# The tail of a fused attention and expert kernel, rearranged as one pipeline over token tiles

## The edit

- **Last step** (`last_step`, written out for each engine). `small_stats` moves to the end of step c = 1 of the last group, `small_scales` and the new `masks` to the end of step c = 2. W_base is loaded whole (4 DMAs of 1 MB) into the dead part of `hid` (chunks 0 and 1) and split into chunks 2 and 3 of it: 8 pieces of 1024 columns and one of A (`WF_PIECES` = 9). Pieces 0 to 3 and A are split in the last step, pieces 5 to 8 by ScalarE at its end and by VectorE one in each of the first four tiles. The maximum of a half tile (8 of them a chunk) becomes one reduction over 4096 elements a chunk. `rescale_out(3, 0)` goes from VectorE to ScalarE. The session mask on `ws` (128x2048) moves from VectorE to GpSimd.
- **Scales per chunk.** `x1_max(c)`, a GpSimd reduction and `chunk_factors(c)`: four times a chain of 15 small operations.
- **One loop.** i = 0 to 3: `hidden2` in halves, `sources(i-1)`, from i = 2 `route_and_lora(i-2)`, with the 32 `out_quantum` and turns 8 to 15 between; i = 4, 5 with turns 16 to 23; i = 6 to 17 with the base layer of tile j = i-6 and turns 24 to 31; then base tiles 12 to 15. The router runs once a chunk (4 times, a quarter of the size, an Exp each), the gates are turned tile by tile.
- **Banks and buffers.** The hidden layer has two banks (`pj`), sources two (`cx`), base two (`sa`, `sbk`), turns behind k = 8 only `ex`; router, LoRA (two halves) and gates share one bank. The bias is added to x1 ahead of the base sum (`x1_bias`, 1024 wide), so one VectorE operation is left behind each base half tile. `source_lo` becomes a scalar_tensor_tensor, since the scale of the sources now is applied there and in `source_hi`.

```diff
-WB_PIECES = 2 * KT
-A_PIECES = 2
+WF_PIECES = 9
+A_PIECE = 4
...
-        base_bank = [cx[0], cx[1], sa, ex]
-        gate_bank = [sbk, pj[0]]
-        h_bank = [[cx[0], cx[1]], [pj[0], pj[1]]]
+        h_bank = [pj[0], pj[1]]
+        src_bank = [cx[0], cx[1]]
+        base_bank = [sa, sbk]
...
+            for half in range(2):                      # SyncE
+                projected(half)
+                for l in range(2):
+                    n0 = CH * half + 256 * l
+                    sp.dma_start(hid32[:, l, :, 256 * half:256 * (half + 1)],
+                                 w_base_t[:, n0:n0 + 256].rearrange("(k p) n -> p k n", p=P)).then_inc(wf_in[half], 16)
...
+            gp.tensor_tensor(ws, ws, cm_t.unsqueeze(2).broadcast_to([P, NT, HID]), ALU.mult).then_inc(S["wsess_masked"], 1)
...
+            def last_step(p4, out4):                   # VectorE, its end
...
+                pt_copy(p4, 1)
+                x1_add(7)
+                ctx_lo(p4, 0)
+                x1_max(0)
+                wf_lo(1)
+                ctx_lo(p4, 1)
+                chunk_factors(0)
+                add_out(out4, 7)
+                add_out(out4, 6)
+                small_operands()
+                dve.wait_ge(S["bias_done"], 1)
+                dve.tensor_copy(bias_t, ex[:, 0:B]).then_inc(S["bias_ready"], 1)
+                wf_lo(2)
+                wf_lo(3)
+                wf_lo(A_PIECE)
...
+            for m, turned in enumerate(((8, 9, 10), (11, 12, 13), (14, 15, None), (None, None, None))):   # VectorE
+                if m:
+                    source_bias(m - 1)
+                h2_lo(m, 0)
...
+                h2_lo(m, 1)
...
+                add_out(end4, 2 * m)
+                add_out(end4, 2 * m + 1)
+                wf_lo(A_PIECE + 1 + m)
+                if m == 2:
+                    x1_max(1)
+            chunk_factors(1)
...
+                if i == 5:
+                    route_ranks(0)
+                    x1_max(2)
+            for i in range(6, NT + 2):
+                j = i - 6
...
+                if j:
+                    base_add(2 * j - 1)
+                if j % CT == 0:
+                    route_gates(j // CT)
+                if i <= NT:
+                    source_bias(i - 1)
+                if i < NT:
+                    h2_lo(i, 0)
+                gate_lora(j)
+                if i <= NT:
+                    source_lo(i - 1)
+                x1_bias(j)
+                base_add(2 * j)
...
+            for m in range(CT):                        # ScalarE
+                gelu(m, 0)
+                rescale_pair(m, 0)
+                h2_hi(m, 0)
+                rescale_pair(m, 1)
+                if m:
+                    source_hi(m - 1)
+                gelu(m, 1)
+                rescale_pair(m, 2)
+                h2_hi(m, 1)
...
+            for i in range(6, NT + 2):                 # TensorE
...
+                if i < NT:
+                    hidden2(i, 0)
+                if i <= NT:
+                    sources(i - 1)
+                turn_gates(j)
+                base(2 * j)
+                add_lora(2 * j)
+                if i in (7, 8, 9, 10):
+                    turn(k)
+                if i < NT:
+                    hidden2(i, 1)
+                route_and_lora(i - 2)
+                if i in (7, 8, 9, 10):
+                    turn(k + 1)
+                base(2 * j + 1)
+                add_lora(2 * j + 1)
```

More of the change, by code:

```diff
@@ new lines, in wf_lo, with h2_lo @@
+            def wf_lo(z):
+                dve.wait_ge(S["wf_hi"], z + 1)
+                dve.scalar_tensor_tensor(out=wf_dst(z, 1), in0=wf_raw(z), scalar=wf_scale(z), in1=wf_dst(z, 0),
+                                         op0=ALU.mult, op1=ALU.subtract).then_inc(S["wf_split"], 1)
+            def h2_lo(i, th):
+                for e in range(2):
+                    n = 4 * i + 2 * th + e
+                    dve.wait_ge(S["h2_hi"], n + 1)
+                    t = slice(512 * th, 512 * th + 512)
+                    dve.scalar_tensor_tensor(out=h2[i % 2][:, 1, e, t], in0=g32[:, e, :], scalar=col(SH2 + i // CT),
+                                             in1=h2[i % 2][:, 0, e, t], op0=ALU.mult, op1=ALU.subtract).then_inc(S["h2_split"], 1)
@@ L1107, in _ @@
+            for j in range(NT - 4, NT):
+                base_add(2 * j - 1)
+                if j == NT - 4:
+                    route_gates(NC - 1)
+                gate_lora(j)
+                x1_bias(j)
+                base_add(2 * j)
+            base_add(2 * NT - 1)
         @block.scalar
@@ L1301, in step, with wf_hi @@
                 pieces(3)
+            def wf_hi(z):
+                half = int(z > A_PIECE)
+                if z == A_PIECE:
+                    act.wait_ge(S["wo_ready"], KT * NKV)
+                    act.wait_ge(S["a_in"], 16)
+                else:
+                    act.wait_ge(wf_in[half], 32)
+                    act.wait_ge(S["v_done"], NC * (NKV - 1) + 3 + half)
+                    for u in range(NU):
+                        act.wait_ge(u_done[u], KT * (NC * (NKV - 1) + 3 + half))
+                act.activation(wf_dst(z, 0), wf_raw(z), ACT.Copy, scale=wf_scale(z)).then_inc(S["wf_hi"], 1)
@@ L1518, in step @@
+            def step(p4, ahead, out4):
                 if ahead:
```

771 lines of the change are left out of this document (455 added, 316 removed).

## What the kernel has to compute

```python
x = x + attn(cond(x))          # per-sequence 64x64 mixing, then 4-bit-weight attention, 32 heads, 8 kv heads
# cond2: per-sequence 64 -> 128 layer over the channels, gelu, 128 -> 64 layer, masks
h = gelu(einsum('bct,bch->bht', xm, W_sess[ids]) + b_sess[ids]);  s = (einsum('bht,hs->bst', h, W2) + b2) * tmask
# ffn on s (2048 x 1024): dense base layer plus LoRA of 8 experts, rank 16, the best two gated
base = s @ W_base.T + b_base                       # 1024 x 1024
w = softmax over the top 2 of (s @ W_router.T)     # 8 logits a token
out = x + base + 2 * sum_e w_e * (s @ A_e.T) @ B_e.T
```

## Baseline

| | us |
|---|---|
| median of three runs | 1975.27 |
| the profiled execution's own time | 1964.11 |
| its span, first to last instruction | 1962.0 |
| PE busy | 1733.4 (88%) |
| DVE busy | 1629.2 (83%) |
| ACT busy | 1376.6 (70%) |
| POOL busy | 55.5 (3%) |

### Profiler output for the unedited kernel

The page is one execution under the profiler, slowest core; times in us unless marked ns, Lnnn a source line. Parts: engine busy times, 40 slices in busy tenths (PEclk is TensorE's granted clock), DMA queues, the critical chain, the costliest instruction groups (busy, mean ns, idle before and its releaser), DMA issues.

```text
span 1962.0 us, 38762 instructions
## 1 busy us (share of the span) xinstructions
PE 1733.4 (88%) x14306; PEld 948.8 (48%) x14306; DVE 1629.2 (83%) x2692; ACT 1376.6 (70%) x2339; POOL 55.5 (3%) x50
## 2 busy tenths in 40 slices
PE   4688989998998999899989988998999767779999
PEld 3434544544454445455545444454545455554444
DVE  6598999988998999889989998999999868993222
ACT  2568888887888898778888887988888436960000
POOL 0200000000000000000000000000000001320000
PEclk8799999999999999999999999999999989999999
DMA  6321011020102010201011020102020121110111
GB/s 207 98 69 41 24 54 45 2 74 5 45 1 77 3 44 2 77 3 45 23 55 31 16 60 19 45 1 77 1 64 15 44 106 62 40 45 33 50 48 43
DMA packets 118064, 87.68 MB, mean 45 GB/s; under 512 B 13404, under 2 KB 108004, under 8 KB 117860
## 3 DMA queue, kind: packets, MB, share of 16 engines
q1 hardware_dynamic: 117220, 84.83, 14.3%
q10 hardware_dynamic: 640, 0.13, 0.0%
HBM read 76.55 MB, written 8.39 MB: 43 GB/s over the span
## 4 chain that ended last, share of the span: by engine, by line
PE 44%; DVE 28%; issue 10%; DMA 10%; ACT 5%; SPq 3%; DVEq 0%; POOL 0%; ACTq 0%
PE pj L1428 6%; PE pj L1430 5%; PE cx L1750 4%; DVE y L795 3%; PE tp L1440 3%; PE sa L1495 3%; DMA work<-sv_d 3%; DMA wts<-qo_d 3%; PE sbk L1495 3%; PE sa L1497 3%; PE sbk L1497 3%; DVE work L714 2%; DVE work L716 2%; PE ex L1750 2%; PE sa L1750 2%
## 5 line engine op out<-in xcount | busy, mean ns | idle before, releaser
L1152 ACT ACTIVATE pj<-pj,ratio 128x512 f32<-128x512 f32 x741 | 490.3, 676 | 99.8 <-PE pj L1430 95.9
L1428 PE MATMUL pj<-hid,wts 128*128 128x512 f16 x1024 | 394.9, 386 | 21.8 <-ACT pj L1152 14.0
L1430 PE MATMUL pj<-hid,wts 128*128 128x512 f16 x1024 | 392.8, 384 | 0.0
L1161 ACT ACTIVATE sbk<-sbk,wts 128x512 f32<-128x512 f32 x384 | 256.5, 668 | 38.7 <-PE sbk L1497 36.6
L1161 ACT ACTIVATE sa<-sa,wts 128x512 f32<-128x512 f32 x353 | 237.7, 673 | 62.0 <-PE sa L1497 60.4
L1440 PEld LDWEIGHTS tp<-wts,hid 128*128 128x128 f16 x3072 | 180.1, 98 | 35.8 <-issue 10.3
L1440 PE MATMUL tp<-wts,hid 128*128 128x128 f16 x3072 | 192.4, 219 | 0.0
L1428 PEld LDWEIGHTS pj<-hid,wts 128*128 128x128 f16 x1024 | 100.2, 98 | 174.8 <-ACT pj L1152 64.7
L1152 ACT ACTIVATE ex<-ex,ratio 128x512 f32<-128x512 f32 x224 | 152.8, 682 | 16.2 <-PE ex L1430 15.9
L1428 PE MATMUL ex<-hid,wts 128*128 128x512 f16 x256 | 99.1, 387 | 43.6 <-ACT ex L1152 31.3
L1430 PEld LDWEIGHTS pj<-hid,wts 128*128 128x128 f16 x1024 | 101.1, 99 | 72.5 <-issue 3.0
(11 more groups left out here) (242 smaller groups left out, 3288.0 us busy)
## 6 DMA issues: line engine op xcount, KB each, us to landing
wts<-qo_d SPq DMA_DIRECT2D x64, 256.0 KB, 3.2
y<-x_d SPq DMA_DIRECT2D x7, 2048.0 KB, 7.9
wts<-qq_d SPq DMA_DIRECT2D x35, 256.0 KB, 3.1
int_even<-qq_d SPq DMA_DIRECT2D x29, 256.0 KB, 2.9
out_d<-y SPq DMA_DIRECT2D x12, 512.0 KB, 2.6
work<-qv_d SPq DMA_DIRECT2D x16, 256.0 KB, 6.9
work<-sv_d SPq DMA_DIRECT2D x16, 256.0 KB, 9.0
work<-wb_d SPq DMA_DIRECT2D x8, 512.0 KB, 4.5
```

The source lines that it names most:

```text
L1152: act.activation(unit_bank[u][:, :], unit_bank[u][:, :], ACT.Copy, scale=ratio[:, KT * u + j:KT * u + j + 1]).then_inc(u_scaled[u], 1)
L1161: act.activation(out_bank[t % 2][:, :], out_bank[t % 2][:, :], ACT.Copy, scale=o_ratio[:, REP * t + h:REP * t + h + 1]).then_inc(o_scaled[ ...
L1428: mm(bank[:, :], w_int[:, u, j, :], hid[:, 0, j, CH * c:CH * (c + 1)], start=j == 0, stop=False, skip_group_check=True)
L1430: mm(bank[:, :], w_int[:, u, j, :], hid[:, 1, j, CH * c:CH * (c + 1)], start=False, stop=True, skip_group_check=True).then_inc(u_done[u], 1)
```

## Measured

Run time went down by 1.2%.

| us | before | after |
|---|---|---|
| median of 4 runs each | 1974.96 (1968.48 to 1975.47) | 1949.1 (1948.51 to 1954.39) |
| profiled execution, own time | 1964.11 | 1948.51 |
| its span | 1962.0 | 1946.7 |
| PE, DVE, ACT, POOL busy | 1733.4, 1629.2, 1376.6, 55.5 | 1740.6, 1632.1, 1391.6, 62.1 |

The ratio is 0.9882, 95% interval 0.9856 to 0.9909: 25.9 us faster per launch (by the interval 18 to 28). Forecast were 31.5 us and a time of 1944; the range 1928 to 1965 holds the time. On a second chip the same kernel gave 1939.48 against 1962.59 (0.9891, 0.9866 to 0.9916).

What follows compares the result with a forecast made beforehand. The base loop was taken as TensorE-bound, with 64.7 us of PE idleness ahead. Terms: 1662.4 + 261.2 + 3 + 3.9 = 1930.5 against a span of 1962.0, 31.5 us less; median forecast 1944, range 1928 to 1965.

Steps and rivals of the forecast that it cites:

- inserts in steps 1 and 2: Statistics, scales and masks moved ahead of the last step: 2.3 + 1.7 = 4.0 us added, hardly absorbed by VectorE.
- last step up to the bias: Last step, set by VectorE's queue once its rescale goes to ScalarE: bias there 40.9 us into the step.
- tiles 0, 1, 2, 3: Tiles mixed with chunk 3's output matmuls, a loop through ScalarE's queue: 10.6, 12.3, 12.6, 16.6 us, sum 52.1.
- tiles 4, 5 and the router: Tiles 4 and 5, then VectorE's router ranks, chunk 2 maximum and gates before the first base half tile: 36.2 us.
- PE's part, with 3 of stalls: From the first base half tile on, TensorE's own work sets the time: 261.2 us plus 3 of stalls.
- end behind PE: After TensorE's end, last add and store: 3.9 us, where it was 4.6, since the bias is gone from there.
- A: Rival: the front part is shorter or hidden, 12 us less, 1932 us; chance 0.14.
- B: Rival: VectorE's queue and a slow clock make the front part 18 us longer, 1962 us; chance 0.17 with E.
- C: Rival: handoffs hold the merged loop, LoRA gates 2 us late in each of 12 tiles, 24 us, 1968; chance 0.07.
- D: Rival: gaps in the merged loop lower TensorE's clock, 53 us more at mean 0.83, 1997 us; chance 0.09.
- E: Rival: hidden and base work alternate without overlap in the merged loop, 19 us more, 1963; chance 0.17 with B.
- The first base matmul: Sign of being right: the base layer starts at 1655 to 1670 us; behind 1680 would speak for B.

Runs made afterwards that it cites:

- e0_after: The kernel after, unchanged, run again on a second chip: 1939.48 us against 1962.59 for the kernel before.
- e1_pool_order: The kernel after, with GpSimd's mask of tile 2 ahead of its reduction of chunk 1: 1935.53 us, ratio 0.9871 to the kernel before.
- e3_no_overlap: The kernel after, with all base work behind the last tile of the hidden loop: 1999.23 us, ratio 1.02 to the kernel before.
- e8_no_exp: The kernel after, with the router's Exp replaced by a copy: 1940.49 us, ratio 0.9874 to the kernel before.
- e4_max2_later: The kernel after, with the maximum of chunk 2 at the end of tile 6 and GpSimd's reductions of chunks 2 and 3 behind masks: 1933.12 us, ratio 0.9824.
- e6_all: The kernel after, with maxima of chunks 1 and 2 later, GpSimd's reductions reordered, tile 3's mask on VectorE, gates of tiles 13 to 15 earlier: 1922.28 us.

## Afterwards

### Why the prediction was right, and where it was off

The mechanism is the forecast one: part-idle stages laid under one that PE bounds. Its terms, from the start of the last step, against the profile of after:

| step of the prediction | forecast | measured |
|---|---|---|
| inserts in steps 1 and 2 | 2.3 + 1.7 | 3.5 + 1.7 (2.2 + 1.7 in `e0_after`) |
| last step up to the bias | 40.9 | 39.7 |
| tiles 0, 1, 2, 3 | 10.6, 12.3, 12.6, 16.6 | 10.7, 12.5, 13.6, 21.6 |
| tiles 4, 5 and the router | 36.2 | 33.9 |
| PE's part, with 3 of stalls | 264.2 | 270.5 |
| end behind PE | 3.9 | 3.8 |

From the start of the last step to the end before takes 432.8 us (1962.0 - 1529.24), after 406.3 and `e0_after` 405.1. With the inserts that is 21 and 24 us less, where 31.5 was forecast. The medians moved by 25.9 us on the first chip and 23.1 on the second; the first lies nearer the forecast than the tail alone does, since a median also takes in the head, and that is luck. Tiles 4 and 5 and the last step came 3.5 us under their terms and hide part of what others lack. (The loop of tiles 4 and 5 was summed as 9.6 to 9.8 us; its terms give 9.3 to 9.7.) Two terms were too small:

- **Tile 3, by 5.0 us.** The prediction counted the maximum of chunk 1 in DVE's queue, and the row is there, but not what GpSimd does between a reduction and a mask. `e1_pool_order` shows that this is the cause: with the mask ahead of the reduction tile 3 takes 6 us less. The kernel before gives a hint of it, but not the price of the way back. Behind the chain's reduction the next mask came 14.12 us later for another reason, which would hide it; at the very start of the span, far from the stretch that was read, a reduction follows a memset of GpSimd with 6.08 us of nothing between them (timeline of before):

```profile
0.70 1.80 POOL L495 MEMSET cb<- 128x2048 f32 x1 [0.29 <-POOLq L1827]
8.58 0.39 POOL L499 PARTITION_ALL_REDUCE top<-stat  x1 [6.08 <-issue]
...
1633.28 0.37 POOL L499 PARTITION_ALL_REDUCE top<-stat  x1 [93.37 <-DVE stat L1000]
1647.77 1.05 POOL L517 TENSOR_TENSOR pp<-pp,misc 128x512 f32<-128x512 f32 x1 [14.12 <-DVE pp L1030]
```

- **PE's part, by 6.3 us.** 2.1 are the first half tile at the lower clock level; 1.3 are 19 hidden halves of 1.06 instead of 0.99 us, where the loop of before ran its two banks side by side; 1.3 are gate turns of 0.30 us (1712.64 to 1712.94), priced at 0.22 from the earlier trace rows. The waits were forecast as 3 and are 2.4. The rest, some 2 us, has no row of its own.

The Trainium skill (GPSIMD Engine Reference, Instruction dispatch) says that the first call of a freshly loaded kernel of that engine pays about 6 us for its code, with no instruction visible in the profile. The way to a reduction agrees with it in size (5.96 us in `e1_pool_order`, 6.08 in before); that it is this loading, no run here shows. It does not speak of the way back, which is 7.08 here and is what held tile 3: the way there was hidden in 14.19 us in which GpSimd waited for the maximum. So the rule alone would not have given the term.

The Trainium skill (SBUF — State Buffer, Who interferes with whom) has a VectorE operation with two SBUF inputs, such as `h2_lo`, and a GpSimd one that reads SBUF, such as the mask, exclude each other. The pair of 2.55 us against 1.40 agrees. In the last step, where the prediction named it as 4 us, the mask of `ws` ends at 1544.17 and `rope_add` begins at 1543.96: it takes 0.76 us instead of 0.68, so next to nothing of it was met there. The prediction's own comparison for `h2_lo` (914 ns against 750) was with an operation that reads a PSUM bank, not with the same form; alone, a pair of `h2_lo` takes the 1.40.

**The rivals.** *A* and *B*: the front part, up to the first gate turn, was neither 12 shorter nor 18 longer but 2.7 longer (131.9 against 129.2). *C*, handoffs in the merged loop, is excluded by 2.4 us of PE idleness in all. *D*, the clock, is excluded but for one half tile: 0.99. *E* was the wrong size: `e3_no_overlap` shows that this loop without overlap costs 58 us, not 19, since its tile alone takes 10.9 and not 7.2. Had the overlap failed, the kernel would have become 2% slower. The 0.08 given to slower rested mainly on *D*, and the price of *E* was taken from a loop with other banks and less work for DVE.

**The signs that it named.** PE is busy 99% of the part with the base layer at clock 0.99, and a tile takes 19.9 us with its turns where 17.7 + 1.8 was forecast. The first base matmul, at 1672.9 us, is outside the 1655 to 1670 that were named: the head was 7.2 us later than reckoned, and the tail up to there 3.3 us longer. Tiles 1 and 2 took 12.5 and 13.6 us, about as forecast, but ScalarE, called near 90% busy, is busy 9.84 of 12.5 and 9.95 of 13.6 us, 79 and 73%. Its seven pairs of operations in the prediction's own loop are 9.2 of the 12.0 us, so these tiles are not ScalarE's busy time, as it was argued against *A*, but a loop over three engines. The times came out right and that argument did not.

The small steps held: hidden table loads (`e8_no_exp`), the stall on `sa` gone with DVE's queue late next, a split of 1024 columns 1.28 us on DVE, as taken. Of the gain itself, from the start of the last step: 34.0 us of idle PE instead of 64.7 give 30.7, the end 0.7; against that stand 2.4 us of waits in the part with the base layer, 2.6 us of PE work more (365.98 against 363.40) and the 5.2 us of the inserts, which leaves 21. Of the 7.2 us that PE is busy longer in the whole program (1740.6 - 1733.4), 4.6 lie ahead of the last step.

### What to carry to other kernels

Lay a stage that is bound by latency under one that is bound by an engine, and price it as an in-order queue of every engine, the least busy one too: here GpSimd, busy 3% of the span, held back all the others for 6 us, and the place of its reduction was worth about as much (3.1 us) as that of VectorE's longest operation beside it (2.7). Measure a loop alone before relying on what hides it: merged, its slower tile costs nothing, but the margin that was thought to be 19 us was 58. Compare stages from a common start, since the unchanged head moved by 13.9 us between executions and chips, over half the effect. And where a sum names an engine as full, add up that engine's own terms in it.

### What was not expected of the hardware

- GpSimd going from a tensor operation to a partition reduction takes 5.7 to 6.2 us in which no instruction is shown (`e1_pool_order`, `e4_max2_later`, `e6_all`; from the memset at the start 6.1 to 7.5), and 6.7 to 8.0 on the way back, each time anew. It is not bound to the data: where the engine is idle anyway, it vanishes in that.
- After 6.64 us without work TensorE's first base matmuls ran at the lower level for part of their time (7.47 instead of 5.34 us, granted clock 0.66 over 10 us); after 2.32 us they did not. In all seven profiles with the long wait the first half tile takes 6.85 to 7.68 us, in both with the short one 5.34. The long wait so cost 1.5 to 2.3 us more than its length.
